# Box attention: inverse sums spread by 32-row tiles, two spreads per batch

### What does this kernel compute?

```python
g = relu(einsum('bnmd,hd->bhnm', emb, Wg) + bg[None, :, None, None])
q = (queries @ Wq.T + bq).reshape(b, nq, H, D_K).transpose(0, 2, 1, 3)
k = (keys @ Wk.T + bk).reshape(b, nk, H, D_K).transpose(0, 2, 1, 3)
v = (values @ Wv.T + bv).reshape(b, nk, H, D_V).transpose(0, 2, 1, 3)
a = einsum('bhqd,bhkd->bhqk', q, k) / sqrt(D_K)
mn = softmax(log(clip(g, 1e-06, None)) + a, axis=-1)
out = einsum('bhqk,bhkd->bqhd', mn, v).reshape(b, nq, H * D_V)
return out @ Wo.T + bo
```

### What does the change do?

The spread matrix and the inverse are cut to the 32 rows that hold the head, so each spread matmul takes a tile of 32 rows by 64 columns instead of 128 by 64. There are two spread steps per batch, of 8 heads each, over two PSUM banks, with neighbouring pairs of heads in different banks. One copy of ScalarE takes both banks into the whole of `factors`, which then has no second set: it waits until both products of the spread before have been multiplied. The plan places the second spread behind the second value product.

```diff
@@ -293,7 +293,8 @@
 SIZE_ROWS = RSUM * SIZE_CUT
 FORMS = 2
 HQ = H // G
-NR = NC // 2
+NR = 2
+NP = NC // 2
 SUM_PARTS = 4
 
 
@@ -1884,7 +1885,7 @@
             if late:
                 plan.append(late.pop(0))
         sc = [("S", b, i, j) for i in range(KB) for j in range(4)] if b < B else []
-        pv = [["D"], [], ["R0", "R1"], ["P0"], ["R2"], ["P1"], ["R3", "P2"], ["P3"]] if b else []
+        pv = [["D"], [], ["R0"], ["P0"], ["P1"], ["R1"], ["P2"], ["P3"]] if b else []
         while sc or pv:
             if sc:
                 plan.append(sc.pop(0))
@@ -2111,7 +2112,7 @@
                         pe.wait_ge(g_used, n - 1)
                     if b >= 1 and item[2:] == (0, 0):
                         pe.wait_ge(spread_copied, NR * b)
-                        pe.wait_ge(pv_used, NR * b)
+                        pe.wait_ge(pv_used, NP * b)
                     for j in range(NG4):
                         for r in range(2):
                             at = slice(DK * r, DK * r + rows)
@@ -2131,12 +2132,14 @@
                 elif kind == "R":
                     n = NR * b + item[2]
                     pe.wait_ge(inverse_ready, b + 1)
-                    if item[2] >= 2:
-                        pe.wait_ge(spread_copied, n - 1)
-                    for c in (2 * item[2], 2 * item[2] + 1):
+                    if item[2] >= 1:
+                        pe.wait_ge(spread_copied, n)
+                    for c in range(4 * item[2], 4 * item[2] + 4):
                         for side in range(2):
-                            mm = pe.matmul(k.ps[DK * side:DK * side + DK, G_BANK + 1 - n % 2, c % 2 * S:c % 2 * S + S],
-                                           spread[:, 2 * c + side, :], inverse[:, :], start=True, stop=True,
+                            h = 2 * c + side
+                            own = slice(HS * (h % G), HS * (h % G) + HS)
+                            mm = pe.matmul(k.ps[DK * side:DK * side + DK, G_BANK + c % 2, c // 2 % 2 * S:c // 2 % 2 * S + S],
+                                           spread[own, h, :], inverse[own, :], start=True, stop=True,
                                            skip_group_check=True)
                     mm.then_inc(spread_ready, 1)
                 elif kind == "P":
@@ -2153,7 +2156,7 @@
                                                stop=(kb == KB - 1), skip_group_check=True)
                     mm.then_inc(pv_ready, 1)
                 elif kind == "O":
-                    pe.wait_ge(pv_used, NR * (b + 1))
+                    pe.wait_ge(pv_used, NP * (b + 1))
                     for c in range(NC):
                         mm = pe.matmul(k.ps[:, bank, 0:D], attT[:, c, tile(item[2])], wo[:, tile(c)], start=(c == 0),
                                        stop=(c == NC - 1))
@@ -2180,9 +2183,10 @@
                 if kind == "R":
                     n = NR * b + item[2]
                     act.wait_ge(spread_ready, n + 1)
-                    if n >= 2:
-                        act.wait_ge(pv_used, n - 1)
-                    act.activation(factors[:, n % 2, :, :], k.ps[:, G_BANK + 1 - n % 2, :].rearrange("p (c q) -> p c q", q=S),
+                    if n >= 1:
+                        act.wait_ge(pv_used, 2 * n)
+                    act.activation(factors[:, :, :, :].rearrange("p c a q -> p a c q"),
+                                   k.ps[:, G_BANK:G_BANK + 2, :].rearrange("p a (c q) -> p a c q", q=S),
                                    ACT.Copy).then_inc(spread_copied, 1)
                 if SLOT_USERS.get(kind) != "act":
                     continue
@@ -2258,7 +2262,7 @@
                 elif kind == "P":
                     n = pv_at[item]
                     dve.wait_ge(pv_ready, n + 1)
-                    dve.wait_ge(spread_copied, n + 1)
+                    dve.wait_ge(spread_copied, n // 2 + 1)
                     c = slice(2 * item[2], 2 * item[2] + 2)
                     dve.tensor_tensor(attT[:, c, :], k.ps[:, 6 + n % 2, :].rearrange("p (c q) -> p c q", q=S),
                                       factors[:, n % 2, :, :], ALU.mult).then_inc(pv_used, 1)
```

### Where does the old version spend its time?

One profiled execution on the slowest core, in us unless ns is written; L12 is line 12 of the kernel. 1 busy time (PEld: TensorE's weight loads), 2 busy tenths in 40 slices (PEclk: granted clock), 3 DMA queues, 4 the chain that ended last, 5 costly groups with the idle time before them and its releaser, 6 DMA issues. The chain is left out here.

```text
span 616.4 us, 11650 instructions
## 1 busy us (share of the span) xinstructions
PE 495.4 (80%) x4637; PEld 351.5 (57%) x4637; DVE 371.3 (60%) x819; ACT 280.2 (45%) x403; POOL 129.8 (21%) x132
## 2 busy tenths in 40 slices
PE   4766667887299996546799896999999999999794
PEld 3654334444189996424345463866686678658462
DVE  5475797887625545386887369266446625762534
ACT  3554364767456552625566651571156136114012
POOL 2680000000415873300000038015204300000000
PEclk9998689999659997658799989899999999999899
DMA  9200000510111630481000020016102500430001
GB/s 291 105 0 1 1 1 2 204 71 3 49 54 37 192 107 27 132 198 23 2 2 2 1 69 0 2 70 110 26 1 87 83 1 2 113 57 1 1 1 35
DMA packets 29000, 33.38 MB, mean 54 GB/s; under 512 B 3412, under 2 KB 25588, under 8 KB 28628
## 3 DMA queue, kind: packets, MB, share of 16 engines
q1 hardware_dynamic: 27188, 28.62, 17.6%
q0 software_dynamic: 1472, 3.03, 1.4%
q10 hardware_dynamic: 288, 1.00, 0.5%
HBM read 24.19 MB, written 10.44 MB: 56 GB/s over the span
## 5 line engine op out<-in xcount | busy, mean ns | idle before, releaser
L2249 DVE SCALAR_TENSOR_TENSOR box_e<-ps,box_e 128x512 f32<-128x512 f32 x64 | 41.0, 685 | 44.0 <-PE ps L2119 43.9
L2198 ACT ACTIVATE box_e<-ps 128x1024 f32<-128x1024 f32 x32 | 32.8, 1024 | 58.4 <-PE ps L2103 58.1
L1061 ACT ACTIVATE cross_e<-ps 128x1024 f32<-128x1024 f32 x32 | 32.7, 1023 | 28.2 <-PE ps L985 28.1
L1410 DVE COPY tile_weights<-expert_weights 128x1024 f32 x30 | 22.3, 745 | 38.2 <-PE ps L1739 25.8
L1061 ACT ACTIVATE rotary_e<-ps 128x1024 f32<-128x1024 f32 x32 | 32.8, 1024 | 26.6 <-PE ps L985 26.0
L2185 ACT ACTIVATE box_factors<-ps 128x512 f32<-128x512 f32 x16 | 9.6, 597 | 76.0 <-PE ps L2138 76.0
L2234 DVE TENSOR_REDUCE box_top<-ps 128x4 f32<-128x1024 f32 x32 | 38.4, 1215 | 9.1 <-PE ps L2087 8.7
L1156 DVE TENSOR_REDUCE rotary_top<-ps 128x4 f32<-128x1024 f32 x32 | 37.9, 1220 | 5.8 <-PE ps L967 5.1
L1156 DVE TENSOR_REDUCE cross_top<-ps 128x8 f32<-128x1024 f32 x32 | 37.7, 1220 | 5.9 <-PE ps L967 5.5
L2087 PE MATMUL ps<-box_k,box_q 64*128 64x256 f32 x256 | 35.5, 400 | 2.7 <-DVE box_top L2234 2.4
L2098 PE MATMUL ps<-box_q,box_k 64*128 64x256 f32 x256 | 35.7, 398 | 0.6 <-DVE box_top3T L2238 0.5
(11 more groups left out here) (295 smaller groups left out, 1067.7 us busy)
## 6 DMA issues: line engine op xcount, KB each, us to landing
expert_weights<-in_experts SPq DMA_DIRECT2D x1, 4096.0 KB, 13.3
box_pairs<-pair_features SPq DMA_DIRECT2D x64, 64.0 KB
pair_features<-late_box_feat SPq DMA_DIRECT2D x3, 1024.0 KB, 3.9
wide<-in_wide SPq DMA_DIRECT2D x4, 512.0 KB, 7.6
slots<-in_empty_slots SPq DMA_DIRECT2D x2, 975.0 KB, 12.5
late_box_rows<-in_box_rows SPq DMA_DIRECT2D x3, 512.0 KB, 5.0
box_pairs<-size_waves SPq DMA_DIRECT2D x16, 80.0 KB
pair_features<-early_box_feat SPq DMA_DIRECT2D x1, 1024.0 KB, 7.2
```

Of the source, the lines that this page charges most:

```text
L1061: act.activation(n.e[:, r % 4, :, :].rearrange("p g c -> p (g c)"), k.ps[:, bank:bank + 2, :].rearrange("p a c -> p (a c)"), ACT.Exp, scal ...
L1410: dve.tensor_copy(m.w[j % WEIGHT_RING][:, :], m.experts[:, bass.ds(column, 2 * F)]).then_inc(m.w_copied, 1)
L2198: ins_ = act.activation(e[:, (KB * b + item[2]) % 3, 4 * item[3]:4 * item[3] + 4, :].rearrange("p (c a) q -> p a c q", a=2), k.ps[:, bank: ...
L2249: ins_ = dve.scalar_tensor_tensor(out=part, in0=k.ps[:, G_BANK + 2 * (n % 2) + r, :] .rearrange("p (h q) -> p h q", h=H), scalar=1e-6, in1 ...
```

### How fast was the old version?

| | |
|---|---|
| median of three runs | 621.48 us (618.3 to 622.53) |
| profiled execution: time, span | 618.23 us, 616.4 us |
| TensorE busy, mean granted clock | 495.4 us (80%), 0.919 |
| VectorE busy | 371.3 us (60%) |
| ScalarE busy | 280.2 us (45%) |
| spread matmuls (L2138) | 128 records, median 379 ns |
| copies of the spreads (L2185) | 16 of 597 ns |

### Faster or slower?

The edit saved 0.87% of the run time.

The changed kernel takes 614.34 us (median of 12 runs, 612.25 to 619.03); the kernel before took 619.37 us in the 12 runs beside it. The ratio is 0.9913, 95% interval 0.9887 to 0.9938: about 5.4 us less, with 3.8 to 7.0 us inside the interval.

A forecast was written before the change was run, and what follows sets the result against it. The prediction took TensorE's time between the spreads and the last score reduction to bound the mixed passes; gains of 3 x 1.7 us there plus 1.2 us in the last pass sum to 6.3 us, giving 615.3 us, range 612.0 to 620.0.

The forecast's parts named there:

- Four side by side: Spreads of all four passes: four 32-row tiles overlap at 54 ns per record, a batch's 32 records fall from 3.44 to 1.72 us.
- TensorE's time between the spreads and the last score reduction is what counts: Three mixed passes: TensorE's time from spread to last score reduction sets the end, so each gains about 1.7 us.
- A change of tile shape costs about 0.16 us, three new ones in the last pass: Last pass: three new shape changes at about 0.16 us each cut its gain from 1.72 to 1.2 us.
- The wider copy is hidden: ScalarE's two-bank copy: 1.02 us in place of two of 0.6, hidden behind 1.9 us of products.
- The price of the way to a loss: Spreads: row groups do not overlap, each 32-row tile runs alone; 1.72 us more per batch, 628.5 us; slower by over 1%: 0.06.
- The weight on a gain above 1%: Whole kernel: chance 0.49 of running faster by over 1%, against 0.45 for within 1%.
- The sum: The four passes with spreads: 3 x 1.7 us from the mixed passes plus 1.2 us from the last, 6.3 us.

### Why was the prediction right, and where its sum and the result differ?

The main cause: with each spread matmul cut to the 32 rows that hold its head, four of them run side by side in TensorE where two did, and TensorE's time in those passes sets the end (three mixed passes, where the scores of the next batch lie between the spreads and value products of a batch, and a last pass without scores). Sixteen records of a spread take 1.03 us instead of 1.88, in two steps of each of the four passes. With all 128 rows put back and the rest of the change kept, the kernel took 619.08 us, ratio 0.9998 (0.9973 to 1.0024) to the kernel before, against 0.9913 (0.9887 to 0.9938) for the change.

- **Four side by side: right.** The prediction took 54 ns per record from the pace of the four column tiles of the summing matmuls. Measured, by issuing every spread twice: 53 ns. With all spreads on one row group, so that only two column halves were left, 16 records took 1.87 us. In the second spread of the second pass four records start within 0.03 us; with all 128 rows put back, and with one row group, two do. The number of tiles went from two to four and the pace doubled, from 107 ns (8 records in 0.86 us) to 53 ns. "TensorE: Matmul & The Clock Gate" of the Trainium skill, section "Measured speedup vs the span model", gives 3.07 times for four row tiles of 32. No run here went from one tile to four, so that figure is not tested.
- **TensorE's time between the spreads and the last score reduction is what counts: right.** 1.7 us was forecast for each mixed pass; they gained 1.71, 1.66 and 1.65 us. With the spread matmuls of the changed kernel issued twice, the second and third pass grew by 1.68 and 1.66 us.
- **A change of tile shape costs about 0.16 us, three new ones in the last pass: right in size.** There 16 spread records take 1.03 us, of which 0.86 are 16 at 54 ns, so 0.17 is the change. Ahead of the second spread the 32 records of the value product take 3.60 us, against 3.45 with all 128 rows put back, where the shape stays. The pass gained 1.25 us, forecast 1.2. "TensorEngine Tiling (Array Packing)" of the Trainium skill, section "Tiling Modes", says that a change of the tiling mode drains TensorE. The trace agrees with a pause at the change, of 0.15 to 0.17 us.
- **The wider copy is hidden: right.** It takes 1,023 ns, forecast 1.02 us; ScalarE is done 1.9 us before the multiplication that needs it. With all 128 rows put back, and so with this copy and the new plan alone, the second, third and last pass were as long as before.
- **The price of the way to a loss: not borne out.** Without any overlap of the row groups the forecast put 1.72 us more on each batch, some 7 us. The rows do not give that: 32 records each alone, at twice 107 ns (an estimate), would be 3.4 us more. With all spreads on one row group the two column halves still overlapped, and the second and third pass took 22.67 us, as before the change, and the last 11.91 against 11.46 us.
- **The weight on a gain above 1%: not borne out.** That side had the chance 0.49, a change within 1% had 0.45. The sum was 6.3 us and the passes gained 6.27, but the medians moved by 5.0 us and the ratio by 0.87%, which is within 1%. The 6.3 us are inside the interval of the ratio (3.8 to 7.0 us), so no loss has to be found; still the forecast let the sum reach the measured time in full, and took 621.48 us as its base, which 12 runs put at 619.37. That the forecast of 615.3 us lies within 1.0 us of the measured 614.34 is partly luck: the base was 2.1 us too high and the gain between the medians 1.2 us smaller than forecast, and the two errors work against each other. In the two profiles 1.1 us went to the later start of the first pass and 1.1 us to a lower clock ahead of the last pass, both in steps that the change does not touch. What would have been needed is a look at how far the rest of the kernel varies: 1% of this kernel is 6.2 us, and its runs before the change lay between 616.04 and 622.53.

### What carries over to other kernels?

A matmul whose stationary matrix is zero outside a group of 32 rows can be cut to those rows, and here it paid only when neighbours in the stream sat on different row groups (16 records in 1.03 us, against 1.87 us on one group): put 32-row heads in turn on all groups. This kernel also gives neighbours that share columns different PSUM banks. "TensorEngine Tiling (Array Packing)" of the Trainium skill, section "Restrictions and Gotchas", says that different row tiles write to different banks. The measurement decides for this case: two row groups share each bank, one in the left and one in the right column half, and the four records that start within 0.03 us go two to each bank (read from the order of the heads in the plan). No run put neighbours that share columns into one bank. Read busy time by stage, not over the whole execution: in all, TensorE's rose by 1.1 us, while it fell by 6.3 us in the four passes that were changed. Count changes of tile shape too, 0.15 to 0.17 us each here.

### What did the runs show of the hardware that was not expected?

The granted clock ahead of the last pass differs from run to run over the same steps. The three stretches are the last geometry steps, the very last of them, and the sums; the columns are the length, the busy times of TensorE, its weight loads, VectorE, ScalarE and GpSimd, the granted clock and the DMA. Of the kernel after:

```profile
566.00:571.90 5.90, 5.00 (x76) 4.35 (x73) 5.06 (x9) 1.02 (x1) 0.00 (x0) 1.00 0.01 3
571.90:575.30 3.40, 2.08 (x16) 1.78 (x16) 2.33 (x4) 0.00 (x0) 0.00 (x0) 0.50 0.00 0
575.30:580.70 5.40, 5.30 (x64) 2.43 (x64) 0.01 (x1) 0.00 (x0) 0.00 (x0) 0.68 0.00 0
```

and with all 128 rows put back:

```profile
572.00:577.30 5.30, 4.42 (x70) 3.90 (x67) 4.46 (x8) 1.02 (x1) 0.00 (x0) 1.00 0.01 3
577.30:579.80 2.50, 1.16 (x16) 0.99 (x16) 2.35 (x4) 0.00 (x0) 0.00 (x0) 1.00 0.00 0
579.80:583.50 3.70, 3.64 (x64) 1.98 (x64) 0.00 (x1) 0.00 (x0) 0.00 (x0) 1.00 0.00 0
```

In both, TensorE had waited twice for VectorE, 0.59 and 0.28 us. In the first the clock then stood at 0.50, which is the level of 1.2 GHz, and the 64 summing records took 5.30 us; in the second it stayed at 2.4 GHz and they took 3.66 us. In the profile before the change it fell a little later, to 0.91 and 0.71 in the second and third stretch, and the sums took 5.08 us. The runs with the spreads doubled and with one row group kept the full clock there (sums 3.66 us in both). Whether the shorter passes make the fall likelier stays open; the stretch is worth up to 1.6 us in the sums alone, as much as one pass gained.

The first mixed pass was about 0.5 us longer than the second in all three experiments (all 128 rows put back, every spread issued twice, all spreads on one row group: 23.18 to 23.30 us against 22.7). The timeline with all 128 rows put back, end of the first pass:

```profile
439.14 1.86 POOL L376 TENSOR_SCALAR late_box_distance<-late_box_rows,box_centre_own 128x256 f32<-128x256 f32 x4
439.99 0.20 DVE L2282 CAST box_top<-box_top 128x64 bf16<-128x64 f32 x1
440.21 0.36 DVE L2283 TENSOR_TENSOR box_top_rest<-box_top 128x32 f32<-128x32 f32 x1
440.61 0.43 DVE L2284 CAST box_top<-box_top_rest 128x64 bf16<-128x64 f32 x1
```

The two short VectorE steps after the first cast take 0.36 and 0.43 us while GpSimd works, though the first cast, also in that time, takes 0.20; in the kernel before GpSimd's same steps ran from 435.92 to 437.78 us, ahead of them, and the two took 0.19 and 0.20 us. The transposition of the maxima then began after 0.89 us of idle TensorE, where it was 0.48 before. That the overlap is the cause is read from the times, not tried. "SBUF — State Buffer" of the Trainium skill, section "SBUF: two separate sides", says that VectorE and GpSimd share a pair of ports that one of them holds for a whole instruction; the longer steps here agree with that.
